# A graph network's bucketed message sums: buckets padded to 256 rows, ranks read from PSUM, TensorE's turn placed between picks and sums

## The diff under test

Buckets are padded to 256 rows rather than 512, so a unit of 1,024 rows now has four parts with a bucket each, and the number of units goes from ceil(490 / 16) * 8 = 248 to ceil(882 / 32) * 8 = 224. VectorE adds four parts a unit, not two, and TensorE loads eight bucket columns every two units. In the placement VectorE multiplies the ranks straight from PSUM, and TensorE, not ScalarE's copy, waits for that read. In TensorE's unit loop the turn of unit h+2 stands between the picks of h and the sums of h-1.

```diff
-UNIT = 2 * COLS
+PARTS = 4
+PART = 2 * P
+UNIT = PARTS * PART
 NU = 8
-UNITS = -(-(EP // COLS + NT) // (2 * NU)) * NU
+UNITS = -(-(EP // PART + NT) // (PARTS * NU)) * NU
...
@@ TensorE, placement
+                        if buf or not at_start(h):
+                            pe.wait_ge(s_ranked[k], done(0, h, buf, 1))
                         pe.matmul(ps_rank[k][:, 0:CB], last_row, reached[:, 1 - k], start=True, stop=False)
...
@@ ScalarE, placement
                     act.wait_ge(s_below[k], done(0, h, buf))
-                    act.wait_ge(s_ranked[k], done(0, h, buf, 1))
                     nc.scalar.copy(reached[:, k], ranks_now[:, 0:CB]).then_inc(s_reached[k], 1)
...
@@ VectorE, placement
-                        v.tensor_tensor(ranks[:, k], reached[:, k], hot[:, buf % 2, k * CB:(k + 1) * CB],
+                        v.tensor_tensor(ranks[:, k], (ps_pos, ps_out)[k][:, 0:CB], hot[:, buf % 2, k * CB:(k + 1) * CB],
                                         ALU.mult).then_inc(s_ranked[k], 1)
...
@@ TensorE, picks
-                if buf % NB == 0:
+                if buf % 2 == 0:
...
-                        bucket_at[0:1, 0, ds(h * (2 * NU) + 2 * buf, 2 * NB)], engines=(mybir.EngineType.PE,),
+                        bucket_at[0:1, 0, ds(h * (PARTS * NU) + PARTS * buf, 2 * PARTS)], engines=(mybir.EngineType.PE,),
...
@@ TensorE, sums
-                for a in range(2):
-                    for j in range(TILES):
-                        mm = pe.matmul(summed[buf % 2][:, a], onehot[:, buf % NB, a * TILES + j],
-                                       w_msg[:, buf % 2, a * TILES + j], start=j == 0, stop=j == TILES - 1)
+                for k in range(SLOTS):
+                    mm = pe.matmul(summed[buf % 2][:, k // 2], onehot[:, buf % NB, k], w_msg[:, buf % 2, k],
+                                   start=k % 2 == 0, stop=k % 2 == 1)
                 mm.then_inc(s_outs, 1)
...
-            pipeline(pe, (pick, 0), (sum_unit, 1), (turn_marks, -2), n=NU, trips=UTRIPS)
+            pipeline(pe, (pick, 0), (turn_marks, -2), (sum_unit, 1), n=NU, trips=UTRIPS)
...
@@ VectorE, additions
-                for a in range(2):
-                    home = H[:, ds(homes[2 * (buf % 2) + a], D)]
-                    add = v.tensor_tensor(home, home, summed[buf % 2][:, a], ALU.add)
-                    if a == 0:
+                for q in range(PARTS):
+                    home = H[:, ds(homes[PARTS * (buf % 2) + q], D)]
+                    add = v.tensor_tensor(home, home, summed[buf % 2][:, q], ALU.add)
+                    if q < PARTS - 1:
                         then(add)
```

More of the change, by code:

```diff
@@ L52 @@
 WEIGHT_AT, NORM_AT, ROW_AT = D, D + 1, D + 2
-UNIT = 2 * COLS
+PARTS = 4
+PART = 2 * P
+UNIT = PARTS * PART
 NU = 8
-UNITS = -(-(EP // COLS + NT) // (2 * NU)) * NU
+UNITS = -(-(EP // PART + NT) // (PARTS * NU)) * NU
+IDS = UNITS * PARTS // P
 UTRIPS = UNITS // NU
@@ L69 @@
 assert GROUPS % NB == 0 and NT % (2 * CH) == 0 and SEARCH * SEARCH == EP and N > (P - 1) * NT
+assert IDS * P == UNITS * PARTS and IDS <= 2 * TILES
 assert BCLEARS * ZB * P == BROWS * RW and BCLEARS >= TRIPS and PAD_HALF <= ZW >= ZI and NU == 2 * NB
@@ L134, in gnn @@
         ahead_pairs = ahead_d.rearrange("(n p) f -> p n f", p=P)
-        bucket_units = bucket_d.rearrange("(u a p j) f -> u p a (j f)", a=2, p=P, j=TILES)
+        bucket_units = bucket_d.rearrange("(u q p j) f -> u p q (j f)", q=PARTS, p=P, j=2)
         bucket_parts = bucket_d.rearrange("(p r) f -> p (r f)", p=P)
@@ L148, in gnn @@
         lane = sb("lane", [P, P])
-        half_i = sb("half_i", [P, TILES], I32)
-        half_id = sb("half_id", [P, TILES])
+        part_i = sb("part_i", [P, IDS], I32)
+        part_id = sb("part_id", [P, IDS])
         ones_b = sb("ones_b", [P, P], BF16)
@@ L154, in gnn @@
         row_of = sb("row_of", [P, GROUPS * SLOTS], BF16)
-        half_bucket = sb("half_bucket", [P, TILES])
-        bucket_at = sb("bucket_at", [1, 2, COLS], I32)
+        part_bucket = sb("part_bucket", [P, IDS])
         w_dst = sb("w_dst", [P, 2, 2, P])
@@ L189, in gnn @@
         attr = sb("attr", [2 * DA + 1, NB, COLS])
+        bucket_at = attr[0:1].rearrange("p b c -> p (b c)")[:, 0:2 * UNITS * PARTS].bitcast(I32).rearrange(
+            "p (k n) -> p k n", k=2)
         G = sb("G", [P, NB, SLOTS * D])
@@ L243, in gnn @@
         onehot = tile(NB, SLOTS, P)
-        rows = [t.rearrange("p (a c) -> p a c", a=2) for t in (
+        rows = [t.rearrange("p (q c) -> p q c", q=PARTS) for t in (
             *(whole[:].rearrange("p b c -> p (b c)")[:, k * 2 * TILES * RW:(k + 1) * 2 * TILES * RW]
@@ L311, in gnn @@
         s_prefix = sem("bucket_starts_ready")
-        s_halves = sem("half_buckets_ready")
+        s_parts = sem("part_buckets_ready")
         s_whsq = sem("wh_squares_ready")
@@ L587, in load_unit @@
                     sp.wait_ge(s_wm, udone(h, buf, NU))
-                load(rows[buf], bucket_units[ds(h * NU + buf, 1)].rearrange("u p a c -> p (u a) c"), s_unit[buf])
+                load(rows[buf], bucket_units[ds(h * NU + buf, 1)].rearrange("u p q c -> p (u q) c"), s_unit[buf])
             pipeline(sp, (load_unit, 0), n=NU, trips=UTRIPS)
@@ L612, in _ @@
             pool.iota(lane_i, pattern=[[1, P]], base=0, channel_multiplier=0).then_inc(s_pool, 1)
-            pool.iota(half_i[:], pattern=[[P, TILES]], base=0, channel_multiplier=1).then_inc(s_pool, 1)
+            pool.iota(part_i[:], pattern=[[P, IDS]], base=0, channel_multiplier=1).then_inc(s_pool, 1)
             def wait(s, value):
@@ L791, in _ @@
             pe.wait_ge(s_whc, cdone(0, CP - 1, 1))
-            for c in range(TILES):
-                mm = pe.transpose(ps_out[:, c * P:(c + 1) * P], half_bucket[:, c:c + 1].to_broadcast([P, P]), ident[:])
+            for c in range(IDS):
+                to = (ps_out, ps_pos)[c // TILES]
+                mm = pe.transpose(to[:, c % TILES * P:(c % TILES + 1) * P], part_bucket[:, c:c + 1].to_broadcast([P, P]),
+                                  ident[:])
             mm.then_inc(s_bxs, 1)
@@ L805, in rank @@
                             pe.wait_ge(s_reached[1], done(0, h, buf, 1))
+                        if buf or not at_start(h):
+                            pe.wait_ge(s_ranked[k], done(0, h, buf, 1))
                         pe.matmul(ps_rank[k][:, 0:CB], last_row, reached[:, 1 - k], start=True, stop=False)
                     else:
-                        pe.wait_ge(s_halves, 2)
+                        pe.wait_ge(s_parts, 2)
                         pe.matmul(ps_rank[k][:, 0:CB], last_row, flat_base, start=True, stop=False)
@@ L825, in _ @@
             turned_ps = ps_gv.rearrange("p b k (t e) -> p b (k t) e", e=P)
-            summed = [t[:, 0:2 * D].rearrange("p (a f) -> p a f", a=2) for t in (ps_pos, ps_out)]
+            summed = [t[:, 0:PARTS * D].rearrange("p (q f) -> p q f", q=PARTS) for t in (ps_pos, ps_out)]
             def turn_marks(h, buf):
@@ L838, in pick @@
             def pick(h, buf):
-                if buf % NB == 0:
-                    pe.wait_ge(s_halves, 1)
+                if buf % 2 == 0:
+                    pe.wait_ge(s_parts, 1)
                     buckets[:] = nc.values_load_multi_w_load_instructions(
-                        bucket_at[0:1, 0, ds(h * (2 * NU) + 2 * buf, 2 * NB)], engines=(mybir.EngineType.PE,),
+                        bucket_at[0:1, 0, ds(h * (PARTS * NU) + PARTS * buf, 2 * PARTS)], engines=(mybir.EngineType.PE,),
                         min_val=0, max_val=(NT - 1) * (D + 1),
@@ L847, in pick @@
                 pe.wait_ge(s_dotted, udone(h, buf, 1))
-                for a in range(2):
-                    for j in range(TILES):
-                        mm = pe.matmul(ps_two[:, a, j * (D + 1):(j + 1) * (D + 1)], onehot_t[:, buf % 2, a * TILES + j],
-                                       wh_flat[:, ds(buckets[2 * (buf % NB) + a], D + 1)], start=True, stop=True)
+                for k in range(SLOTS):
+                    col = k % TILES * (D + 1)
+                    mm = pe.matmul(ps_two[:, k // TILES, col:col + D + 1], onehot_t[:, buf % 2, k],
+                                   wh_flat[:, ds(buckets[PARTS * (buf % 2) + k // 2], D + 1)], start=True, stop=True)
                 mm.then_inc(s_wr, 1)
@@ L993, in make_marks @@
                 act.wait_ge(s_outs, udone(h, buf, NB))
-                row_now = rows[buf].rearrange("p a (j f) -> p (a j) f", f=RW)[:, :, ROW_AT]
+                row_now = rows[buf].rearrange("p q (j f) -> p (q j) f", f=RW)[:, :, ROW_AT]
                 for k in range(SLOTS):
@@ L1049, in _ @@
             then(v.tensor_copy(lane[:], lane_i))
-            then(v.tensor_copy(half_id[:], half_i[:]))
+            then(v.tensor_copy(part_id[:], part_i[:]))
             then(v.tensor_tensor(upto[:], ones[:], before[:], ALU.subtract))
@@ L1196, in start_buckets @@
                 counts = ps_pos[:, 0:CB].rearrange("p (c t) -> p c t", t=NT)
```

(28 more changed lines are left out.)

## The program it belongs to

```python
Wh = h @ W + b
Wr, Wc = Wh[row], Wh[col]          # row = src, col = dst; edges sorted by dst
sim = sum(Wr * Wc) / max(norm(Wr) * norm(Wc), EPS)
base = adj_v * softplus(...) * (row != col)
prop_pos = segment_sum((base * relu(sim))[:, None] * Wc, row)
prop_neg = segment_sum((base * -relu(-sim))[:, None] * Wc, row)
out = scale * (c0 * prop_pos + c1 * prop_neg + c2 * Wh)
x = layernorm(x + out)
```

## Where the time went without the edit

| | |
|---|---|
| time, median of 3 (lowest to highest) | 9484.91 us (9474.8 to 9494.67) |
| profiled execution: its time, its span | 9488.91 us, 9487.1 us |
| busy: PE, PEld, DVE, ACT, POOL | 61%, 37%, 48%, 35%, 54% |
| mean granted TensorE clock | 0.746 |
| convolutions: 40ths 3 to 11 of the span, PE busy and clock in tenths | 7 or 8, and 7 or 8 |
| placement (inside 5,700 to 8,250 us), PE busy and clock in tenths | 4 (one 5), and 5 (one 6) |
| unit stage (about 8,250 to 9,400 us), PE busy and clock in tenths | 9, and 9 (which stands for 9 or 10) |

### Profiler output for the unedited kernel

The page is one execution under the profiler, slowest core; times in us unless marked ns, Lnnn a source line. Parts: engine busy times, 40 slices in busy tenths (PEclk is TensorE's granted clock), DMA queues, the critical chain, the costliest instruction groups (busy, mean ns, idle before and its releaser), DMA issues. The chain is left out here.

```text
span 9487.1 us, 103602 instructions
## 1 busy us (share of the span) xinstructions
PE 5743.7 (61%) x22770; PEld 3507.9 (37%) x22771; DVE 4596.7 (48%) x10612; ACT 3303.9 (35%) x6385; POOL 5115.0 (54%) x5308
## 2 busy tenths in 40 slices
PE   0067878878830777777777524344444444499997
PEld 0033434434310333333333212222222222299997
DVE  2545555555532333433333344444444444477777
ACT  0023333333310333333333211111111111299996
POOL 5666666666656666666666555666666666400000
PEclk9977878788865777777777755555555555599998
DMA  8233344344331333333333201111111111122221
GB/s 330 76 107 117 115 122 118 116 118 121 117 116 47 84 88 86 92 86 87 91 86 93 64 27 56 52 53 53 52 53 51 53 53 52 47 59 59 59 60 48
DMA packets 561658, 798.11 MB, mean 84 GB/s; under 512 B 162634, under 2 KB 306890, under 8 KB 553386
## 3 DMA queue, kind: packets, MB, share of 16 engines
q1 hardware_dynamic: 371944, 482.15, 16.6%
q0 software_dynamic: 172640, 195.75, 8.5%
q10 hardware_dynamic: 16994, 119.45, 3.1%
HBM read 497.93 MB, written 298.87 MB: 84 GB/s over the span
## 5 line engine op out<-in xcount | busy, mean ns | idle before, releaser
L692 POOL DMA_INDIRECT rows_by_src_bucket<-arena,put_idx x1568 | 1545.3, 986 | 971.3 <-DVE arena L1345 519.8
L624 POOL DMA_INDIRECT G<-h_rows,src_idx x1568 | 1483.0, 946 | 835.3 <-issue 467.9
L624 POOL DMA_INDIRECT G<-in_x,src_idx x1470 | 1395.1, 949 | 795.8 <-issue 427.5
L1166 DVE TENSOR_TENSOR_SCAN xd_t<-same,xd_t,ps_two 128x512 f32<-128x512 bf16 x588 | 749.6, 1275 | 1011.9 <-remote 794.5
L741 PE MATMUL ps_gv<-attr,w_attr 65*128 65x512 f32 x1568 | 1094.6, 836 | 196.9 <-issue 99.1
L744 PE MATMUL ps_gv<-arena,w_src 128*128 128x512 f32 x1568 | 1046.0, 805 | 0.0
L806 PE MATMUL ps_pos<-arena 128*128 128x392 f32 x390 | 316.1, 912 | 1090.6 <-DVE arena L1189 762.2
L723 PE MATMUL ps_two<-ident,inj 128*128 128x128 f32 x2352 | 438.0, 318 | 866.7 <-DMA inj<-first_edge_rows 639.4
L921 ACT COPY arena<-ps_out 128x512 f32<-128x512 f32 x392 | 230.5, 588 | 1913.3 <-remote 1451.8
L1337 DVE TENSOR_TENSOR arena<-arena 128x392 f32<-128x392 f32 x392 | 223.3, 570 | 1235.4 <-ACT arena L971 790.5
L1228 DVE TENSOR_SCALAR arena<-ps_gv 128x512 f32<-128x512 f32 x392 | 267.1, 681 | 1113.1 <-remote 693.1
(11 more groups left out here) (222 smaller groups left out, 10314.4 us busy)
## 6 DMA issues: line engine op xcount, KB each, us to landing
inj<-first_edge_rows SPq DMA_DIRECT2D x588, 256.0 KB
running_sums<-arena SPq DMA_DIRECT2D x392, 256.0 KB
same<-same_dst SPq DMA_DIRECT2D x1176, 64.0 KB
rows_by_src_bucket<-zeros ACTq DMA_DIRECT2D x62, 1072.0 KB
first_edge_rows<-zeros ACTq DMA_DIRECT2D x56, 896.0 KB
attr<-in_attr_t SPq DMA_DIRECT2D x392, 128.0 KB
G<-h_rows,src_idx POOLq DMA_INDIRECT x1568
rows_by_src_bucket<-arena,put_idx POOLq DMA_INDIRECT x1568
```

The source lines that it names most:

```text
L624: pool.indirect_dma_start(out_, None, table_in, bass.IndirectOffsetOnAxis(ap=index, axis=0)).then_inc(s, 16)
L692: pool.indirect_dma_start(bucket_d, bass.IndirectOffsetOnAxis(ap=put_idx[:, buf, k:k + 1], axis=0), put[:, buf, k], None).then_inc(s_added ...
L1166: v.tensor_tensor_scan(xd_t[:, buf % 2], same[:, buf], ps_inj, xd_t[:, 1 - buf % 2, COLS - 1:COLS], ALU.mult, ALU.add).then_inc(s_scan, 1)
```

## A guess before measuring

The prediction took a series chain of marks, turn and sums to bound the unit loop: 224 x 7.15 = 1,602 us, 458 more than before (about 1,144), with zero for the placement, giving 9,940 us, range 9,810 to 10,070.

## On the chip

The kernel now needs 8.7% more time.

| | before | after |
|---|---|---|
| time, median (lowest to highest) | 9491.33 us (9474.8 to 9517.01) | 10321.3 us (10309.78 to 10333.98) |
| runs | 8 | 8 |
| ratio, 95% interval | | 1.0872, 1.0858 to 1.0886 |
| profiled execution: its time, its span | 9488.91, 9487.1 us | 10334.45, 10332.5 us |
| mean granted TensorE clock | 0.746 | 0.675 |

Of the 845 us that the span grew, 824 are in the unit stage, which now makes fewer units and needs almost twice as long for each.

What follows compares the result with a forecast made beforehand.

Steps and rivals of the forecast that it cites:

- The ring: Unit loop: marks (3.54 us), turn (1.04) and sums (1.97) run in series in each unit, 6.7 us at full clock.
- The clock: Unit loop: TensorE about 73% busy, granted clock estimated at 0.85, stretching turn and sums by some 0.5 us to 7.15 a unit.
- Two more additions a unit, which still fit: Unit loop: VectorE gets two more additions of 0.22 us each a unit, and these still fit.
- The 111 us that finer padding was to save: Unit loop: 224 units in place of 248, at the old pace of 4.61 us a unit, would save 111 us.
- The way in which the forecast could have failed: Unit loop: marks never late through overlooked slack, 224 units at 4.61 us, 9,375 us in all; chance of faster 0.07.
- The placement: Bucket placement: freeing the copy from the earlier multiply and reading ranks from PSUM end no wait, counted as zero.

## Looking back

### Why the forecast had the right direction and half the size

**The main cause.** Each unit has marks (one-hot tiles that ScalarE makes), a turn (TensorE transposes them), picks and sums (TensorE uses the turned and the unturned marks) and additions (VectorE). TensorE's new order, with the turn of unit u directly ahead of the sums of u-3, makes marks, turn and sums follow one another in every unit, because the marks of u+1 need the buffer that those sums release. With this order alone put into the kernel before, its unit stage went from 1,165 to 2,186 us. With the order kept and eight mark buffers instead of four, the changed kernel went from 1.0872 to 1.0046 of the time before. So it is order and buffer count together, and neither by itself.

**The ring: right.** The forecast said that marks, turn and sums would follow in series in each unit, and took 3.54 us of marks, 1.04 of turn, 1.97 of sums and hand-overs, 6.7 us at full clock. With 14 useless turns a unit filling TensorE's waits, the changed kernel's ring ran at full clock and took 6.52 us, and a single unit of the changed kernel at full clock took 6.51.

**The clock: wrong, and this is the step that failed.** The forecast reasoned that TensorE would be 73% busy and read a granted clock of 0.85 off stages that were 70 to 80% busy, which gave 7.15 us a unit. It was 0.53, and 8.88 us a unit: 224 x 1.73 = 388 us, which is the whole miss (10,321 - 9,940 = 381). The clock has two levels, 1.2 and 2.4 GHz, and a unit takes 8.97 us at the low one and 6.51 at the full one, so a mean read off other stages was no guide. At the low level TensorE's own work takes 8.70 us of the unit and leaves 0.27 us idle, at the full level the ring leaves 1.90 us idle. In the changed kernel the clock rose eleven times in the stage and was lost each time after one or two waits of 1.90 us. Busy share doesn't tell the levels apart: TensorE was busy for 566.25 us of 600 at a clock of 0.53, and for 565.73 of 600 at 1.00 with the useless turns. The size of the clock's part is the difference of these two kernels' stages, 1,989 - 1,472 = 517 us, and the ring at full clock makes the other 307 of the 824 us by which the unit stage grew.

The Trainium skill, TensorE: Matmul & The Clock Gate, section "What's actually happening", says that half rate is the default, that activity releases it, and that these are the two states. The trace agrees on the two states: picks of 16 matmuls took 3.62 or 1.95 us. The same page, section "A second HAM failure mode: psum-queue depth-cycling", tells of a kernel whose throughput fell because small idle times between groups of matmuls brought the clock down again and again. The kernel with the old order and four parts behaves like that: waits of up to 1.3 us, and a mean clock of 0.86.

**"Two more additions a unit, which still fit": wrong.** The forecast let VectorE's two more additions fit into the old unit of 4.61 us. They took its additions from 0.57 to 1.27 us a unit and made it the engine with the longest unit, 5.19 us where TensorE and ScalarE need 4.5. Even in the kernel with eight mark buffers, nearly all at full clock, 224 units at 5.19 us (1,163 us) take longer than 248 at 4.61 (1,144 us). And since TensorE's sums wait for the additions to release their PSUM bank, the excess reached the clock too: with the old order put back the changed kernel was still slower than the one before, ratio 1.0162, and with half of the additions left out it was 0.9942. The 111 us that finer padding was to save never came. The way in which the forecast could have failed, 9,375 us by a loop at its old pace, would have needed this.

**The placement: nearly right.** It (the ranks multiplied straight from PSUM, and TensorE waiting for that read) was counted as zero. Put alone into the kernel before it measured 1.0017 (1.0006 to 1.0027), some 16 us. The reading that no wait ends there was not the full story, but at 2% of the 830 us it decided nothing.

**What stays open.** Why the clock stays low with 0.27 us of waiting a unit in the changed kernel and high with 0.37 us a unit in the one with the useless turns wasn't tried. It can be said only that the latter kept the high level and that the changed kernel lost it each time. Why the ranks from PSUM cost 16 us is open as well.

### What to carry to other kernels

Before an engine's stages are put in another order, go round each buffer's release: which stage frees it, who refills it, and does the refill now stand between two stages of the same step? Such a ring costs its whole length per unit; here four more buffers took it away. Where TensorE is the busy engine, work out a loop at both of its clock levels, not at a mean, and check if a unit's waits could drop it to the lower; fewer units are no gain if each carries more work on an engine that was only 20% from the limit.

### What was not expected of the hardware

- Adding 3,136 useless turns of 128x128 made the kernel over 400 us faster (10,321 to 9,888 us; 1.0872 to 1.036 of the kernel before), by lifting the granted clock from 0.53 to 1.00 in a stage where TensorE was 94% busy in both.
- In the changed kernel the full clock never outlasted two waits of 1.90 us, in any of its eleven rises, and the mean from 8,320 to 10,280 us was 0.52.
- With 0.27 us of waiting in each 8.97 us the clock stayed at 1.2 GHz but for those short rises, and in the kernel with the useless turns, with 0.37 us in each 6.52 us it stayed at 2.4 GHz.
